# Layer 1's experts in blocks of 64 slots, two side by side on TensorE, with tokens stationary and the weights kept in SBUF

### Which function is being tuned?

```python
routing_weights = softmax(x @ gate_w.T)            # 1024 tokens, 32 experts
topk_w, topk_idx = top_k(routing_weights, 4)       # normalised to sum 1
for each expert:                                   # D 256, hidden 96
    gate, up = split(x @ gu_w.T)
    y = (silu(gate) * up) @ dn_w.T
    acc = acc + w_e[:, None] * y
out = acc + sigmoid(x @ shared_gate) * shared_out
```

### What was edited?

Blocks have 64 slots, so 96 of them hold every routing, in 24 steps of four blocks. The tokens become the stationary operand, 64 columns a block, and the weights stream; two blocks write the two halves of the partitions. All gate and up weights are loaded once into the buffer that layer 0's experts have left, all down weights into space that the routing has left. TensorE reads the step's four expert numbers into registers, twice a step. The even block's weights are addressed by register in place; the odd block's are first copied to a fixed place, gate and up by VectorE, down by ScalarE. The hidden values now come out with the token on the partition and are transposed on TensorE and evicted by ScalarE before the down product.

```diff
-BLOCK = 128
-BLOCKS = E1 + (TOKENS * TOPK - E1) // BLOCK
-BLOCKS += -BLOCKS % 16
-ROWS1 = BLOCKS * BLOCK
 STEP = 2 * P
 AHEAD = 8
+BLOCK = 64
+SPANS = E1 + (TOKENS * TOPK - E1) // BLOCK
+SPANS += -SPANS % (AHEAD * STEP // BLOCK)
+ROWS1 = SPANS * BLOCK
+BLOCKS = ROWS1 // P
+LEVELS = TOKENS // BLOCK
+STEP_SPANS = STEP // BLOCK
+GU1 = DC * 2 * H1
...
+        down1_w = sb("down1_w", [P, (E1 + 1) * D])
...
+        gu1_w = ew[:].rearrange("p k f -> p (k f)").rearrange("p (e w c f) -> p e w c f", e=E1, w=2, c=DC)
+        spare = hshT[:].rearrange("p j t -> p (j t)")
+        odd_gu = spare[:, 0:4 * GU1].rearrange("p (b u w c f) -> p b u w c f", b=2, u=2, w=2, c=DC)
+        odd_down = spare[:, 4 * GU1:4 * GU1 + 8 * D].rearrange("p (b u d) -> p b u d", b=4, u=2)
+        def step_experts(engine, s):
+            return nc.values_load_multi_w_load_instructions(
+                blk_e[0:1, bass.ds(s * STEP_SPANS, STEP_SPANS)], engines=[engine], min_val=0, max_val=E1 - 1)[1]
...
-        def load_block_weights(engine, s, k, j):
-            e = engine.value_load(blk_e[0:1, bass.ds(s * 2 + j, 1)], min_val=0, max_val=E1 - 1)
-            engine.dma_start(ew[:, k, j * 384:(j + 1) * 384],
-                             t["experts1_gu"][bass.ds(e, 1)].rearrange("a p f -> (a p) f")
-                             ).then_inc(weights_loaded[k], 16)
-            engine.dma_start(ew[0:H1, k, 768 + j * D:768 + (j + 1) * D],
-                             t["experts1_d"][bass.ds(e, 1)].rearrange("a p f -> (a p) f")
-                             ).then_inc(weights_loaded[k], 16)
...
+            def load_experts1():
+                sp.wait_ge(moe0.y_done, moe0.steps)
+                sp.dma_start(gu1_w.rearrange("p e w c f -> p e (w c f)"),
+                             t["experts1_gu"].rearrange("e p f -> p e f")).then_inc(gu1_loaded, 16)
+            def load_tokens1():
+                with sp.Fori(1, moe1.steps // AHEAD) as m:
+                    for k in range(AHEAD):
+                        s = m * AHEAD + k
+                        sp.wait_ge(moe1.xt_done, s - (AHEAD - 1))
+                        sp.dma_start(xb[:, k], dst_tokens(moe1.tokens[bass.ds(s * STEP, STEP), :])
+                                     ).then_inc(moe1.tokens_loaded[k], 16)
+            def load_down1():
+                sp.wait_ge(moe1.rows_ready, 1)
+                sp.wait_ge(moe1.slots_ready, 2)
+                sp.dma_start(down1_w[0:H1, 0:E1 * D].rearrange("p (e d) -> p e d", d=D),
+                             t["experts1_d"].rearrange("e p d -> p e d")).then_inc(down1_loaded, 16)
...
-                                else:
-                                    ins = mm(bank[2 + parity][0:hidden, (w * 2 + u) * P:(w * 2 + u + 1) * P],
-                                             ew[:, k, o:o + hidden], xbT[:, parity, c, u * P:(u + 1) * P],
...
+                def span_experts(s):
+                    return step_experts(mybir.EngineType.PE, s)
+                def gate_up1(s, k, first):
+                    parity = k % 2
+                    e = span_experts(s)
+                    pe.wait_ge(moe.xt_copied, s + 1)
+                    pe.wait_ge(odd_gu_copied, s + 1)
+                    if not first:
+                        pe.wait_ge(moe.h_ready, s - 1)
+                    for u in range(2):
+                        for c in range(DC):
+                            for q in range(2):
+                                w = (odd_gu[:, parity, u, :, c, :] if q else
+                                     gu1_w[:, bass.ds(e[2 * u], 1), :, c, :].rearrange("p e w f -> p (e w) f"))
+                                ins = mm(bank[2 + parity][q * BLOCK:(q + 1) * BLOCK, u * 2 * H1:(u + 1) * 2 * H1],
+                                         xbT[:, parity, c, u * P + q * BLOCK:u * P + (q + 1) * BLOCK], w,
+                                         start=(c == 0), stop=(c == DC - 1))
+                    ins.then_inc(moe.gu_done, 1)
+                def turn_hidden(s, k, first):
+                    parity = k % 2
+                    pe.wait_ge(moe.h_ready, s + 1)
+                    if not first:
+                        pe.wait_ge(moe.h_copied, s - 1)
+                    for u in range(2):
+                        ins = nc.tensor.transpose(bank[6 + parity][0:H1, u * P:(u + 1) * P], h_tok[:, parity, u, :],
+                                                  ident[:])
+                    ins.then_inc(moe.h_turned, 1)
+                def down1(s, k, first):
+                    parity = k % 2
+                    e = span_experts(s)
+                    pe.wait_ge(moe.h_copied, s + 1)
+                    pe.wait_ge(odd_down_copied, s + 1)
+                    if not first:
+                        pe.wait_ge(moe.y_copied, s - 1)
+                    for u in range(2):
+                        for q in range(2):
+                            w = odd_down[0:H1, k % 4, u, :] if q else down1_w[0:H1, bass.ds(e[2 * u] * D, D)]
+                            ins = mm(bank[4 + parity][q * BLOCK:(q + 1) * BLOCK, u * D:(u + 1) * D],
+                                     hT[0:H1, parity, u, q * BLOCK:(q + 1) * BLOCK], w, start=True, stop=True)
+                    ins.then_inc(moe.y_done, 1)
...
+                def steps1(m, first, last):
+                    for k in range(AHEAD):
+                        s = m * AHEAD + k
+                        if not (last and k == AHEAD - 1):
+                            turn(s + 1, m + (k + 1) // AHEAD, (k + 1) % AHEAD, first and k == 0)
+                        gate_up1(s, k, first and k < 2)
+                        if not (first and k < 1):
+                            turn_hidden(s - 1, (k - 1) % AHEAD, first and k < 3)
+                        if not (first and k < 2):
+                            down1(s - 2, (k - 2) % AHEAD, first and k < 4)
...
+                def copy_down(s, k):
+                    e = step_experts(mybir.EngineType.Activation, s)
+                    if not (isinstance(s, int) and s < 4):
+                        act.wait_ge(moe.y_done, s - 3)
+                    for u in range(2):
+                        ins = run(odd_down[0:H1, k % 4, u, :], down1_w[0:H1, bass.ds(e[2 * u + 1] * D, D)], ACT.Copy)
+                    ins.then_inc(odd_down_copied, 1)
+                def copy_hidden(s, parity):
+                    act.wait_ge(moe.h_turned, s + 1)
+                    run(hT[0:H1, parity].rearrange("p u t -> p (u t)"), bank[6 + parity][0:H1, 0:2 * P], ACT.Copy
+                        ).then_inc(moe.h_copied, 1)
...
-                def next_weights(s, k, first=False):
-                    if not first:
-                        act.wait_ge(moe.y_done, s - 1)
-                        load_block_weights(nc.scalar, s + (AHEAD - 2), (k - 2) % AHEAD, 1)
...
+                    act.wait_ge(down1_loaded, 16)
...
-                        next_loads(s, s)
+                        if s:
+                            copy_hidden(s - 1, (s - 1) % 2)
+                        copy_down(s, s)
...
-                        up = bank[2 + parity][:, 2 * P:4 * P].rearrange("p (u t) -> p u t", u=2)
-                        ins = v.tensor_tensor(hT[0:hidden, parity], h_silu[0:hidden, parity], up[0:hidden], ALU.mult)
+                        up = bank[2 + parity][:, 0:4 * H1].rearrange("p (u f) -> p u f", u=2)[:, :, H1:2 * H1]
+                        ins = v.tensor_tensor(h_tok[:, parity], h_silu[:, parity, :, 0:H1], up, ALU.mult)
...
+                def copy_gate_up(s, parity):
+                    e = step_experts(mybir.EngineType.DVE, s)
+                    for u in range(2):
+                        ins = v.tensor_copy(odd_gu[:, parity, u].rearrange("p w c f -> p (w c f)"),
+                                            gu1_w[:, bass.ds(e[2 * u + 1], 1)].rearrange("p e w c f -> p (e w c f)"))
+                    ins.then_inc(odd_gu_copied, 1)
...
                 with dve.Fori(1, moe.steps // AHEAD) as m:
                     for k in range(AHEAD):
                         product(m * AHEAD + k, k % 2)
-                        copy_y(m * AHEAD + (k - 1), (k - 1) % AHEAD, False)
-                copy_y(moe.steps - 1, AHEAD - 1, False)
+                        if moe is moe1:
+                            copy_gate_up(m * AHEAD + (k + 2), k % 2)
```

More of the change, by code:

```diff
@@ L149, in program @@
         iota_e = sb("iota_e", [P, E0])
-        iota_blk = sb("iota_blk", [P, TILES])
-        iota_j = sb("iota_j", [P, BLOCKS])
+        iota_blk = sb("iota_blk", [P, LEVELS])
+        iota_j = sb("iota_j", [P, SPANS])
         iota_p = sb("iota_p", [P, P])
@@ L212, in program @@
         idxf = sb("idxf", [P, TOPK, TILES])
-        onehot = sb("onehot", [P, KT, E0])
-        prod = sb("prod", [P, KT, E0])
+        routing = ctx.enter_context(ExitStack())
+        onehot = sb("onehot", [P, KT, E0], stack=routing)
+        prod = sb("prod", [P, KT, E0], stack=routing)
+        place_hot = sb("place_hot", [P, KT, P], BF16, stack=routing)
```

(155 more changed lines are left out.)

### What did one profiled run look like?

How to read it: one execution, slowest core, us unless ns; L and a number is a source line. 1 busy time by engine, 2 the same in 40 slices (tenths; PEclk the granted TensorE clock), 3 DMA queues, 4 the chain that set the end, 5 groups by cost and what they waited for, 6 DMA issues and landing times.

```text
span 675.2 us, 10583 instructions
## 1 busy us (share of the span) xinstructions
PE 563.3 (83%) x3384; PEld 440.8 (65%) x3384; DVE 393.1 (58%) x906; ACT 339.8 (50%) x788; POOL 349.7 (52%) x272
## 2 busy tenths in 40 slices
PE   7998999999999999969899876047999189999910
PEld 5965777777777777746458755046548179999900
DVE  4842255887888799998863323089658113333325
ACT  4856688999899899983132311023231033323201
POOL 1000003677778588882357777430088716666633
PEclk8999899999999999989799979559899779999965
DMA  8778900122312213102904972350047469999245
GB/s 296 259 252 303 367 22 1 47 79 67 115 69 89 98 63 125 64 0 65 371 25 127 364 268 77 114 177 0 1 145 239 147 200 328 327 331 337 69 133 179
DMA packets 67420, 106.96 MB, mean 158 GB/s; under 512 B 8464, under 2 KB 55976, under 8 KB 67120
## 3 DMA queue, kind: packets, MB, share of 16 engines
q1 hardware_dynamic: 44848, 75.32, 32.7%
q10 hardware_dynamic: 14848, 15.47, 7.5%
q0 software_dynamic: 7680, 15.62, 6.9%
HBM read 80.16 MB, written 31.59 MB: 166 GB/s over the span
## 4 chain that ended last, share of the span: by engine, by line


## 5 line engine op out<-in xcount | busy, mean ns | idle before, releaser
L585 POOL DMA_INDIRECT results_dram<-yb,row_put x96 | 94.9, 988 | 57.2 <-issue 35.9
L544 POOL TENSOR_TENSOR y_ssm<-y_ssm,weighted 128x1024 f32<-128x1024 f32 x32 | 75.7, 2368 | 42.3 <-DVE weighted L1375 42.1
L1026 ACT ACTIVATE xbT<-bank 128x512 f32<-128x512 f32 x48 | 28.5, 597 | 121.3 <-PE bank L921 98.6
L1369 DVE TENSOR_TENSOR_SCAN bank<-bank,drive 128x512 f32<-128x512 f32 x64 | 78.5, 1227 | 1.9 <-POOL drive L525 0.3
L525 POOL TENSOR_TENSOR drive<-du_sb,b_bc 128x1024 f32<-128x1024 f32 x32 | 75.6, 2364 | 2.8 <-DMA c_bc<-bc_dram 2.8
L1026 ACT ACTIVATE probs<-probs,negmax 128x256 f32<-128x256 f32 x128 | 63.3, 501 | 7.9 <-DVE negmax L1348 7.8
L756 PE MATMUL bank<-vo_w,attT 128*128 128x256 f32 x256 | 61.7, 384 | 1.8 <-ACT attT L1026 1.3
L944 PE MATMUL bank<-xbT,ew 128*96 128x128 f32 x512 | 62.6, 276 | 0.2 <-ACT xbT L1026 0.2
L804 PE MATMUL bank<-probsT,ctxN_cur 128*128 128x512 f32 x128 | 60.6, 596 | 1.3 <-ACT probsT L1026 1.3
L748 PE MATMUL bank<-ctxT,qT 128*128 128x256 f32 (+1 forms) x256 | 61.4, 383 | 0.0
L742 PEld LDWEIGHTS bank<-xnT,qk_w 128*128 128x128 f32 x256 | 48.7, 190 | 18.9 <-issue 13.8
(11 more groups left out here) (175 smaller groups left out, 986.7 us busy)
## 6 DMA issues: line engine op xcount, KB each, us to landing
ew<-in_experts_w SPq DMA_DIRECT2D x16, 768.0 KB
b_bc<-bc_dram SPq DMA_DIRECT2D x16, 512.0 KB, 3.5
c_bc<-bc_dram SPq DMA_DIRECT2D x16, 512.0 KB, 4.7
slots_dram<-zeros SPq DMA_DIRECT2D x4, 2048.0 KB, 16.8
xb<-slots_dram ACTq DMA_DIRECT2D x32, 256.0 KB
ew<-in_experts_gu SPq DMA_DIRECT2D x40, 192.0 KB
fold_w<-in_fold_w SPq DMA_DIRECT2D x8, 640.0 KB, 6.0
ew<-in_experts_gu ACTq DMA_DIRECT2D x24, 192.0 KB
```

The source lines that it names most:

```text
L544: nc.gpsimd.tensor_tensor(y_ssm[:, c, :], y_ssm[:, c, :], weighted[:, c, :], ALU.add).then_inc(y_added, 1)
L585: nc.gpsimd.indirect_dma_start(out=moe.results, out_offset=bass.IndirectOffsetOnAxis(ap=row_put[:, 2 * s + u:2 * s + u + 1], axis=0), in_= ...
L1026: return nc.scalar.activation(out_, in_, func, **kw)
L1369: v.tensor_tensor_scan(bank[STATE_BANK][:], bank[DECAY_BANK[h]][:], drive[:, c, r], 0.0, ALU.mult, ALU.add).then_inc(scan_done, 1)
```

### What were the times without the change?

| | |
|---|---|
| median of 3 runs | 676.08 us (673.03 to 678.88) |
| profiled execution | 676.94 us, span 675.2 us |
| PE busy | 563.3 us (83%) |
| DVE, ACT, POOL busy | 393.1, 339.8, 349.7 us |
| mean granted TensorE clock | 0.921 |
| DMA, mean rate | 158 GB/s |
| layer 1's expert steps on PE | from 543.02 to 643.91 us |
| 600 to 620 us | PE busy 20.00 of 20.00 us, clock 1.00, DMA share 1.09, 335 GB/s |

### Faster or slower?

Change in run time: +2.7%.

The changed kernel takes 694.59 us (694.01 to 696.98), the kernel before 677.11 us in the same comparison: 1.0274 times as long, with a 95% interval of 1.0219 to 1.0328. It is 17.5 us slower, where 11 us less were forecast.

What follows compares the result with a forecast made beforehand. Layer 1's expert stage was taken as bound by TensorE, 32 steps of 3.05 us. Loop, start and tail summed to 676 - 4 - 5 - 2, about 665 us, with a range of 645 to 700.

Steps and rivals of the forecast that it cites:

- All three terms of the forecast's sum: Layer 1's expert loop about 4 us shorter, its start about 5 us earlier, the tail about 2 us shorter.
- the loop: Layer 1's expert stage: 24 steps of 3.8 to 4.0 us, 91 to 96 us, only about 4 us shorter.
- the start: Before layer 1's loop: weight transfers no longer run beside the scatter, so the loop starts about 5 us earlier.
- the tail: After layer 1's loop: about 2 us saved, as GpSimd's stores keep up.
- a set of four: Layer 1's loop: reading a step's four expert values costs about 1 us, partly hidden; a step takes 3.8 to 4.0 us.
- The way to the other side: Layer 1's loop: values read serially, about 0.6 us each, 5.5 us a step, near 704 us; slower by over 1%: 0.30.
- two blocks side by side: Layer 1's matmuls: two half-size blocks run together on TensorE, as layer 0's two halves already do.
- TensorE's streams: Layer 1's step on TensorE: 0.45 + 1.5 + 0.2 + 1.0, about 3.1 us, 75 us in all, 22 us less.
- layer 0's ratio: Layer 0: 32 side-by-side instructions of 64 columns take 1.15 us, against 1.91 for 16 of 128; applied to layer 1.

Runs made afterwards that it cites:

- the kernel with 32 steps: The changed kernel with 128 blocks of 64 instead of 96, so 32 steps instead of 24, the added ones holding padding: 733.28 us in one run.

### Why was the prediction wrong?

**The main cause.** The kernel became 17.5 us slower because TensorE's own sequencer now reads the experts' numbers into registers, twice a step, and the matmuls queue behind it. With those reads left out, and the address arithmetic that hangs on them, the even blocks using fixed experts, the kernel took 669.2 us instead of 694.6, and the step fell from 4.53 to 3.40 us. With half of the values read, and nothing else changed, it took 677.6 us. With the copies of odd weights on VectorE and ScalarE and their reads left out instead, it took 691.6 us: they were worth 3.0 us. All three terms of the forecast's sum came out on the other side in the profiled executions: the loop 11.0 us longer instead of 4 shorter, the start 2.4 later instead of 5 earlier, the tail 3.6 longer instead of 2 shorter.

**The step that failed: "If a set of four costs about 1 us and part of it hides behind queued matmuls, a step takes 3.8 to 4.0 us".** The price was too low. The trace has a load of 0.33 to 0.53 us and four rounds of register arithmetic and bounds check, 0.28 us each, about 1.55 us a set. Part of it does hide: two sets are 3.1 us and made the step only 1.13 us longer, 4.53 against 3.40 without reads. But the step is not the matmuls' time and some exposed rest; it is the sequencer's own sum. Two sets are 3.1 us, and in the step from 593.47 to 597.92 us 0.81 us behind the first set and 0.55 us behind the second went into handing out matmuls and waits, 1.4 in all. So the sequencer works all through the step, while the matmul array, which it feeds, is idle for 20% of it and more (15.5 to 16.0 of 20 us busy). With half of the values, a set takes about 1.15 us, the same sum gives 2.3 + 1.4 = 3.7 us, and the step measured 3.72. The loads start while earlier matmuls still run, but the array empties its queue before the last value is checked: it stood idle 0.47 us ahead of gate and up, 0.43 us ahead of down. At 4.53 us, 24 steps are 109 us, where 32 of 3.05 were 98. The way to the other side that the prediction named, values read one after another, 5.5 us a step and 704 us, was this mechanism with the price of one value set too high, 0.6 us instead of about 0.39 (1.55 over four). Its 704 us came within 10 us of the 694.6 partly by luck: it had the loop 35 us longer, where it was 11.0, and start and tail 7 us shorter, where they were 6.0 longer.

**What was right: two blocks side by side.** The even and the odd block's matmuls start 0.01 us apart, and from the second pair of 192 columns on the next one follows after 0.16 us. The Trainium skill, in "TensorE: Matmul & The Clock Gate", section "Part 3: Packing small matmuls — row/col tiling", says that matmuls on separate tiles of the array run concurrently; this trace agrees, with those 0.01 us.

**The term that was too small: TensorE's streams.** They were put at 3.1 us a step. Without reads they take 3.40, TensorE being busy for 20.00 of 20 us: gate and up 1.45 (1.5 forecast) and down 1.02 (1.0) came as forecast, the two added transposes took 0.35 (0.2) and the token transposes 0.59 (0.45). That gate and up came so close is partly luck: the 1.5 was said to follow from layer 0's ratio, 1.15 to 1.91 us, but gate and up stream half more columns than before, and at that ratio their 1.75 us would become 1.75 x 1.5 x 1.15 / 1.91, about 1.6 us. The excess lies in the full-width transposes that now stand between pairs of half width: from the first of the four token transposes to the next matmul it is 0.59 us, where the same four took 0.44 before a full-width matmul. So the smaller blocks are worth 98 - 24 x 3.40, about 16 us in the loop, not 22; in the trace of the kernel without register reads and copies in its loop, first transposes to last store took 89.9 us against 105.2. That kernel ended at 668.2 us, only 8 us below the kernel before, since the later start and the longer tail, below, took the rest back.

**The start: forecast 5 us earlier, it came 2.4 us later** (545.42 against 543.02 us). The stretched issue of GpSimd's scatter was blamed on the weight transfers beside it. They are gone, and it is as long as before, 4.03 us. After the change, with VectorE's instructions beside it:

```profile
509.75 1.76 DVE L1698 TENSOR_TENSOR block_hot<-iota_j,part_f 128x1536 bf16<-128x1536 f32 x1
...
510.90 1.46 POOL L644 DMA_INDIRECT slots_dram<-xn,slot_i  x1 [0.30 <-issue]
511.43 4.42 DVE L1700 TENSOR_TENSOR place_hot<-iota_p,part_f 128x4096 bf16<-128x4096 f32 x1
512.67 4.03 POOL L644 DMA_INDIRECT slots_dram<-xn,slot_i  x1 [0.30 <-issue]
```

and before it:

```profile
509.86 2.29 DVE L1589 TENSOR_TENSOR block_hot<-iota_j,part_f 128x2048 bf16<-128x2048 f32 x1
...
511.01 2.00 POOL L618 DMA_INDIRECT slots_dram<-xn,slot_i  x1 [0.30 <-issue]
...
512.07 4.42 DVE L1591 TENSOR_TENSOR place_hot<-iota_p,part_f 128x4096 bf16<-128x4096 f32 x1
```

Each of these issues ends about 0.86 us after the VectorE comparison that it overlaps, here and in the traces of all the other kernels. Where the change made the comparison shorter, 1.76 us instead of 2.29, the issue beside it fell from 2.00 to 1.46 us. So what stretches the issue is VectorE's instruction and not the weight transfers; no run took the instruction away. The Trainium skill, in "SBUF — State Buffer", section "🔬 SBUF: two separate sides", tells that a VectorE instruction with two inputs in SBUF holds the ports that it shares with GpSimd for its whole length, and that a GpSimd instruction that reads SBUF then waits; the trace agrees: the comparison's two inputs and the scatter's slots lie in SBUF, and the end of the issue follows the end of the comparison.

What made the start later lies behind the last issue. The down weights, now loaded in one piece from 524 us on, arrive among the scatter's writes. Issues and landings from 520 to 550 us after the change (the last number is the median us to landing):

```profile
down_w<-in_experts_d SPq DMA_DIRECT2D x1, 3072.0 KB, 17.7
...
slots_dram<-xn,slot_i POOLq DMA_INDIRECT x15, 6.1
```

In the same stretch before, the scatter's landings took 2.4 us:

```profile
slots_dram<-xn,slot_i POOLq DMA_INDIRECT x15, 2.4
```

The last scatter was issued at 538.0 us after the change and at 537.9 before; the first token loads, which wait for it to land, at 542.48 and 540.33 us. In the changed kernel and the five made from it the last scatter lands 0.2 to 0.9 us after the down weights, 3.5 to 5.5 us after its issue, against 2.4 us before. That this transfer holds up the scatter was read from the traces alone. The down weights themselves were there in time, at 541.8 us. The start varies by more than the 2.4 us: in the traces of four kernels that differ from the changed one only inside the loop, the loop begins between 545.8 and 549.9 us.

**The tail: forecast 2 us shorter, it came 3.6 us longer.** Last store to end is 27.0 us before and 30.6 after. The kernel ends when GpSimd has drained, and that drain grew from 7.01 us:

```profile
L115 POOLq DRAIN  x1: 7007/7007/7007, 667.9 to 667.9; - x1
```

to 10.76 us after the change:

```profile
L119 POOLq DRAIN  x1: 10763/10763/10763, 681.2 to 681.2; - x1
...
L119 SPq DRAIN  x1: 7/7/7, 687.6 to 687.6; - x1
```

SyncE, whose last store to the output had landed, was done at 687.6 us; the span ends at 692.2.

### What carries over to other kernels?

Before addressing operands of TensorE by registers, count the values that its sequencer must read in a step, with their checks (here about 0.39 us a value in sets of four), add what it needs to hand out the step's matmuls and waits (here 1.4 us), and set that against the time of the matmuls in the same step (here 3.40 us): what the array gains from better packing is lost as soon as the sequencer's sum is longer. Let an engine read only the values that it uses; that alone gave back 17 of 17.5 us here. When a view names another engine as what ended a wait, look at the waiting engine's own sequencer too: VectorE's copy was named here, and taking it out left the idle time where it was, 0.39 to 0.44 us of 0.47.

### What did the runs show that was not expected?

With fewer indirect transfers GpSimd's last drain was longer. It took 7.01 us with 64 result stores in the kernel before, 10.76 us with 48 in the changed kernel and in each of the four experiments with 24 steps, and 7.0 us again with 64 in 32 steps. So the rest of the change, which the kernel with 32 steps has too, doesn't make it longer. Whether it is the number of transfers or something else that goes with the number of steps is not shown, nor by what rule.

A register load of two values from every other place took 0.52 us, one of four neighbours 0.33 us (medians).
